# Four heads on one score bank, and two of sixteen coarse products read from a copy

**Profiler page.** One profiled execution on the slowest core, in us unless ns is written; L12 is line 12 of the kernel. 1 busy time (PEld: TensorE's weight loads), 2 busy tenths in 40 slices (PEclk: granted clock), 3 DMA queues, 4 the chain that ended last, 5 costly groups with the idle time before them and its releaser, 6 DMA issues. The chain is left out here.

```text
span 3607.3 us, 70834 instructions
## 1 busy us (share of the span) xinstructions
PE 3537.8 (98%) x26499; PEld 2022.3 (56%) x26499; DVE 3154.5 (87%) x5168; ACT 2539.5 (70%) x4751; POOL 704.1 (20%) x509
## 2 busy tenths in 40 slices
PE   5999999999999999999999999999999999999999
PEld 4998644455554444555545444555544455555898
DVE  7996888898888888888888889888888888883898
ACT  4664377777777777777777777777777777777565
POOL 5991100000000000000000000000000000001697
PEclk8999999999999999999999999999999999999999
DMA  3003512111111111111111111111111111120100
GB/s 138 19 19 134 155 35 42 34 28 36 37 34 28 37 36 34 28 36 37 34 28 34 38 33 27 37 35 35 26 37 36 33 28 35 43 59 23 40 19 22
DMA packets 282100, 148.59 MB, mean 41 GB/s; under 512 B 181792, under 2 KB 233408, under 8 KB 280768
## 3 DMA queue, kind: packets, MB, share of 16 engines
q1 hardware_dynamic: 276976, 140.37, 15.7%
q10 hardware_dynamic: 4816, 4.10, 0.4%
HBM read 106.79 MB, written 32.51 MB: 39 GB/s over the span
## 5 line engine op out<-in xcount | busy, mean ns | idle before, releaser
L1634 DVE TENSOR_REDUCE tops<-coarse 128x1 f32<-128x512 f32 x4024 | 2535.0, 682 | 286.8 <-PE coarse L1408 286.2
L1570 ACT ACTIVATE x_all<-fine 128x512 f32<-128x512 f32 x4096 | 2115.1, 602 | 760.8 <-PE fine L1442 760.7
L1408 PE MATMUL coarse<-key_a,slots 64*128 64x512 f32 (+1 forms) x4064 | 1433.5, 421 | 1.7 <-PEq L900 1.2
L1408 PEld LDWEIGHTS coarse<-key_a,slots 64*128 64x128 f32 (+1 forms) x4064 | 625.0, 185 | 893.5 <-DVE tops L1634 695.5
L1462 PE MATMUL o_ps<-x_all,values 128*17 128x512 f32 x8192 | 1078.0, 598 | 0.0
L1442 PE MATMUL fine<-slots,key_b 33*128 33x512 f32 (+1 forms) x3072 | 892.3, 402 | 0.0
L1442 PE MATMUL fine<-slots,key_a 48*128 48x512 f32 x2048 | 699.0, 419 | 0.0
L1442 PE MATMUL fine<-slots,area 64*128 64x512 f32 x2048 | 648.4, 394 | 0.0
L1442 PEld LDWEIGHTS fine<-slots,key_b 33*128 33x128 f32 (+1 forms) x3072 | 505.2, 187 | 57.7 <-ACT x_all L1570 1.7
L1442 PE MATMUL fine<-area,key_d 49*128 49x512 f32 x2048 | 411.2, 393 | 0.0
L1442 PEld LDWEIGHTS fine<-slots,area 64*128 64x128 f32 x2048 | 379.6, 186 | 33.9
(11 more groups left out here) (237 smaller groups left out, 3134.6 us busy)
## 6 DMA issues: line engine op xcount, KB each, us to landing
slots<-scratch_c_query SPq DMA_DIRECT2D x256, 64.0 KB, 2.0
slots<-scratch_c_query SPq DMA_DIRECT2D x124, 128.0 KB, 2.8
slots<-scratch_q SPq DMA_DIRECT2D x384, 32.0 KB, 1.8
slots<-scratch_q SPq DMA_DIRECT2D x128, 64.0 KB, 1.9
area<-scratch_q SPq DMA_DIRECT2D x128, 64.0 KB, 2.0
slots<-neg_max SPq DMA_DIRECT2D x512, 0.5 KB, 2.0
area<-neg_max SPq DMA_DIRECT2D x512, 0.5 KB, 2.0
x_all<-in_L_attn_X SPq DMA_DIRECT2D x4, 1024.0 KB, 12.5
```

The lines of the kernel that those rows point to most:

```text
L1408: return pe.matmul(bank, queries.coarse[head][t % queries.COARSE[head]][rows, q * P:(q + 1) * P], key_a[t // NQB % 2][rows, kb * 512:(kb + ...
L1570: act.activation(probs[:, ring(group - (slot == GROUP_BEFORE), slot), r, :], fine[slot % 2][:, r, :], ACT.Exp).then_inc(probs_ready, 1)
L1634: dve.tensor_reduce(tops[t % 2][:, head * QT + q, idx % KB:idx % KB + 1], coarse_bank(t, idx), AX.X, ALU.max).then_inc(tops_ready, 1)
```

**Timings so far.**

| | before |
|---|---|
| median of 3 runs | 3609.47 us (3608.14 to 3612.97) |
| profiled execution | 3609.12 us, span 3607.3 us |
| TensorE matmul busy | 3537.8 us (98%) |
| TensorE weight load busy | 2022.3 us (56%) |
| DVE busy | 3154.5 us (87%) |
| ACT busy | 2539.5 us (70%) |
| GpSimd busy | 704.1 us (20%) |
| mean granted TensorE clock | 0.994 |

**Task.**

```python
x = x + 0.5 * ffn(layernorm(x), w_gate, w_up, w_down)      # blockwise FP4 quantised products, silu(gate) * up
h = layernorm(x)
ctx = h @ We.T                                              # 4096 x 32
influence = einsum('bqe,bke->bqk', ctx, ctx)                # the same for every head
Q, K, V = heads(h @ Wq.T), heads(h @ Wk.T), heads(h @ Wv.T) # 16 heads of 16 channels
scores = einsum('bhqd,bhkd->bhqk', Q, K) / 4 + 0.1 * influence[:, None]
x = x + einsum('bhqk,bhkd->bhqd', softmax(scores), V).merge_heads() @ Wo.T
x = x + 0.5 * ffn(layernorm(x), w_gate, w_up, w_down)
```

**Change tried.** A step now has four heads, so there are 32. The influence part is computed once for four heads ("direct" and "crossed" products of the shared keys `key_c`), and each head is added by one product of 49 rows; the next three heads take the one before out and put their own in, as the second head did. A group (four key tiles of 128) goes in four segments of 7, 6, 7 and 6 waves. A product with V block takes one half r of one pair for four heads in place of both halves for two, and the halves now add up in PSUM, so `add_halves` goes. The low keys have one buffer a head in place of two, and are loaded in four pieces where the four heads change. Coarse queries have one buffer a head. The first coarse pass has 128 products in place of 64, and the lead before the loop is 16 in place of 8. Besides, ACT copies coarse products 4 and 12 of each sixteen to `top_copy`, and DVE reduces them from there, four and one turns later than their order.

```diff
-HEADS = 2
+HEADS = 4
+HEADS_OF_KEYS = 2
-RING = 8
+RING = 16
-LEAD = 8
-SEGMENTS = [("CfffffC", "ffffCfC"), ("CfffffC", "fCfCfff")]
-TILES_OF_SEGMENT = [(0, 3), (2, 1)]
-PARTS = [["keys", "cross", "low"], ["old", "new"]]
+LEAD = 16
+SEGMENTS = [("CfffffC", "fCffffC"), ("CffCff", "fCfffC"), ("CfffffC", "fCffCff"), ("CffffC", "fCfffC")]
+COPIED = {4: (4, 1), 12: (1, -1)}
+TILES_OF_SEGMENT = [(0, 6), (1, 7), (2, 4), (3, 5)]
+GROUP_BEFORE = (6, 7)
+FIRST_PARTS, NEXT_PARTS = ["direct", "crossed", "new"], ["old", "new"]
...
     def units(self):
-        units = [(0, head, q, r, kb) for head in range(HEADS) for q in range(QT) for kb in range(PIECES - 2) for r in range(2)]
-        return units + [(0, head, q, r, kb) for head in range(HEADS) for kb in range(PIECES - 2, PIECES) for q in range(QT) for r in range(2)]
+        units = [(0, head, q, r, kb) for head in range(HEADS_OF_KEYS) for q in range(QT) for kb in range(PIECES - 2) for r in range(2)]
+        units += [(0, head, q, r, kb) for head in range(HEADS_OF_KEYS) for kb in range(PIECES - 2, PIECES) for q in range(QT) for r in range(2)]
+        return units + [(0, head, q, r, kb) for head in range(HEADS_OF_KEYS, HEADS) for q in range(QT) for kb in range(PIECES) for r in range(2)]
...
+        def is_copied(n):
+            return FIRST_COPIES <= n < UNITS * STEPS and n % UNITS_IN_GROUP in COPIED
+        turns = sorted(range(UNITS * STEPS), key=lambda n: n + COPIED[n % UNITS_IN_GROUP][0] + 0.5 if is_copied(n) else n)
...
                 def wait_for_unit(t, idx):
...
-                    pe.wait_ge(tops_ready, UNITS * t + idx - COARSE + 1)
+                    before = UNITS * t + idx - COARSE
+                    if is_copied(before):
+                        pe.wait_ge(top_copied, copied_until[before + 1])
+                    else:
+                        pe.wait_ge(tops_ready, reduced_until[before])
...
+                    if what in ("direct", "crossed"):
                         rows = half_rows(r, 0, HALF)
-                        keys, query = key_c[rows, cols], queries.cross[half][rows, :]
+                        keys, query = key_c[rows, cols], (queries.direct if what == "direct" else queries.crossed)[half][rows, :]
                     else:
                         rows = half_rows(r, 0, LOW_ROWS)
-                        keys, query = (key_low[0][kp][rows, cols], queries.negated[half][rows, :]) if what == "old" else (key_low[1][kp][rows, cols], queries.low[1][half][rows, :])
+                        keys, query = (key_low[head - 1][rows, cols], queries.negated[head - 1][half][rows, :]) if what == "old" else (key_low[head][rows, cols], queries.low[head][half][rows, :])
...
-                    for r in range(2):
-                        for head in range(HEADS):
-                            kt, part = 2 * (2 * g + which) + r, HEADS * r + head
-                            last = pe.matmul(o_ps[32 * part:32 * part + DK + 1, :], v_all[:, head_of(s, head), kt, :], probs[:, ring(g, HEADS * head + which), r, :],
-                                             start=g == 0 and which == 0, stop=g == NG - 1 and which == 1)
+                    for head in range(HEADS):
+                        last = pe.matmul(o_ps[32 * head:32 * head + DK + 1, :], v_all[:, head_of(s, head), kt, :], tile_of(group, HEADS * chain + head, r)[0],
+                                         start=g == 0 and which == 0, stop=g == NG - 1 and which == VISITS - 1)
...
+                def copy_top(n):
+                    if is_copied(n):
+                        act.wait_ge(coarse_ready, n + 1)
+                        if copied_until[n] > 0:
+                            act.wait_ge(tops_ready, max(reduced_until[m] for m in range(n - UNITS_IN_GROUP, n) if is_copied(m)))
+                        act.activation(top_copy[:, :], coarse_bank(*divmod(n, UNITS)), ACT.Copy).then_inc(top_copied, 1)
...
-                        dve.wait_ge(coarse_ready, UNITS * t + idx + 1)
-                        dve.tensor_reduce(tops[t % 2][:, head * QT + q, idx % KB:idx % KB + 1], coarse_bank(t, idx), AX.X, ALU.max).then_inc(tops_ready, 1)
+                    if is_copied(n):
+                        dve.wait_ge(top_copied, copied_until[n + 1])
+                    else:
+                        dve.wait_ge(coarse_ready, n + 1)
+                    dve.tensor_reduce(tops[t % 2][:, head * QT + q, idx % KB:idx % KB + 1], top_copy[:, :] if is_copied(n) else coarse_bank(t, idx), AX.X, ALU.max).then_inc(tops_ready, 1)
```

**Effect.** The kernel now needs 11.0% more time.

The kernel after took 4008.54 us (4008.38 to 4008.69, 4 runs) against 3609.26 us before: a ratio of 1.110, with a 95% interval of 1.1086 to 1.1113. It is 399 us slower. A fall to 3544 us was forecast.

What follows compares the result with a forecast made beforehand. The prediction took TensorE to bound the attention loop. Saving 120 us of waves, less 43 us of early reductions, plus 9 us gave 86 us, or 3524 us; 20 us of new waits made 3544 us, range 3510 to 3595.

Steps and rivals of the forecast that it cites:

- TensorE sets the time of the loop, and two waves of 28 go, 120 us.: Attention loop, bound by TensorE: 26 waves replace 28 per four-head group, saving two of 0.24 us in 256 groups, 120 us.
- 72 more reductions before the loop cost 43 us.: Before the loop: larger first coarse pass and lead add 72 DVE reductions of 0.60 us, costing 43 us.
- The 9 us of coarse waves that leave the loop: In the loop: 36 waves fewer, because their coarse products move ahead of it, a gain of 9 us.
- DVE and ACT have room, 9.8 and 9.3 us in 10.8.: Per four-head group of 10.8 us: DVE's 16 reductions need 9.8 us, ACT's 18 exponentials and copies 9.3 us.
- 0.08 us of new waits in a group, 20 us in all.: In the loop: an allowance for new waits as margins shrink, 0.08 us per group, 20 us.
- the 86 us that the forecast's sum gave ahead of this allowance: Whole kernel: net gain of 120 - 43 + 9 = 86 us, or 3524 us, before new waits.
- a slow end in these segments: Short segments stall on banks DVE or ACT frees late, 0.5 us or more per group, 128 us: 3650 us; slower, chance 0.09.

**Why the prediction was wrong.**

The main cause: each of the two copies stands at a place in ACT's fixed order where it makes the next thing that TensorE needs late. The kernel took 4008.5 us. With both copies kept and each moved by one exponential in ACT's order, it took 3532.3 us, and with none 3578.6 us, against 3609 to 3612 us for the two-head kernel. So without copies the four-head change gains 34 us, and the copies in their places cost 430 us on top of that.

In the terms used here, a wave is two score products side by side on the two halves of the array, and a segment is six or seven waves and a block of products with V. A group is four segments and sixteen coarse products; ACT copies numbers 4 and 12 of these, counted from 0, from PSUM to SBUF. Each is the first coarse product of a six-wave segment.

The steps of the forecast:

- *TensorE sets the time of the loop, and two waves of 28 go, 120 us.* This held with the copies moved: segments of seven waves took 2.81 us and those of six 2.60, so four segments took 10.8 us, which is what was forecast; two groups of the two-head kernel took 11.3 us for the same work. In the kernel as it was changed it did not hold: ACT's order set the time of the six-wave segments.
- *72 more reductions before the loop cost 43 us.* They cost about 45: DVE's run of first reductions, from the first to the last, grew from 45.6 us (383.7 to 429.3 us) to 90.9 us (385.6 to 476.6 us). The 9 us of coarse waves that leave the loop for it were not measured apart.
- *DVE and ACT have room, 9.8 and 9.3 us in 10.8.* True as loads. With the copies moved DVE was busy 92% and ACT 86% of the loop.
- *0.08 us of new waits in a group, 20 us in all.* This step failed. The waits were 1.93 us a group: the six-wave segments took 3.59 and 3.54 us where 2.60 was possible. In the 247 groups with copies that is 477 us, and moving the copies gave back 476. With the copies moved the kernel was 80 us faster than the two-head kernel beside it, near the 86 us that the forecast's sum gave ahead of this allowance.

Both losses can be followed in the trace. For the first copy, ACT sat idle for 0.51 us waiting for the first score tile of the segment, with the copy standing behind that exponential. The copy started 1.55 us after its product, where 0.54 was possible. It ended at about 1502.7 us, and TensorE, which gives the same bank to the product three later, waited until 1502.79. For the second, the copy stood ahead of an exponential of the segment before. It needs a product that TensorE computes only after its V block, so ACT waited 0.72 us for it with that exponential behind it, and TensorE then waited for that exponential to give it the bank back. With only the first copy in its place the kernel took 3834.8 us, and with only the second 3780.8 us, 256 and 202 us above the kernel without copies. The Trainium skill, "PSUM — Partial Sum Buffer", section "Engine vs sequencer instructions", says that ScalarE's queue is strictly first in, first out; the trace agrees, since ACT idled 0.51 us ahead of an exponential while the product for the copy was there.

The forecast did see a slow end in these segments, with banks freed late by DVE or ACT, at a chance of 0.09 and 0.5 us a group. It reasoned from how much ACT had to do in 2.6 us. The amount was no obstacle: with the copies one place away the same 2.6 us held four exponentials and a copy. What decided was the order of each copy and the exponential beside it: TensorE needed the first copy sooner than the exponential ahead of it, and the exponential behind the second copy sooner than that copy. The forecast did not lay out that order. The place is in the diff: a second number of 1 puts a copy behind the first exponential of its own segment, and -1 puts one ahead of the last exponential of the segment before.

The copies are worth something when they stand right: 3532.3 against 3578.6 us, 46 us. The six-wave segments took 2.60 us with them and 2.69 without. The traces show where this comes from. The weights of the product that takes the copied bank are loaded 1.18 us after the copied product began, and 1.28 us after it when DVE frees the bank itself. Copy and reduction start alike, 0.53 to 0.54 us after the product, but the copy takes 0.60 us and the reduction 0.68. In two segments of 247 groups, 0.10 us makes 49 us, close to the 46. Besides, the copy holds the scores outside the three banks, so DVE can come to them later. No run separates the two effects.

**What to carry to other kernels.**

When an instruction is put into another engine's order, write down for that place what it waits for, what stands behind it, and which engine waits for that. Comparing loads tells nothing of it: here one place in ACT's order was worth about 1 us in every six-wave segment, at the same load. A copy that frees a bank belongs right behind the product that fills it and ahead of anything that waits for a later product. It should never stand ahead of work that the product's own engine needs before it gets there. When a kernel gets slower while all engines get idler, look for a wait that comes once in every period and count it: 39 waits in 39 periods named the cause here.

**What the runs showed of the hardware.**

- A reduction of 128x512 from the copy in SBUF took 676 ns and one from a PSUM bank 685 ns, so reading a copy saves DVE next to nothing. The Trainium skill, "VectorE: DVE Perf Modes", section "The perf-mode tier table (the rule you actually need)", lists `tensor_reduce` at 1x for fp32 whether it reads SBUF or PSUM; the two durations agree.
- DVE at 92% busy in the loop, with two of sixteen products read from a copy, hardly held TensorE back: waves came at TensorE's pace of about 0.23 us, and six-wave segments took 2.59 to 2.64 us. With three banks and no copy they took 2.69 us.
- ACT copied a 128x512 float32 bank in 594 to 598 ns, and DVE reduced one in about 684 ns. Where a bank has to come free for the product three later, the copy freed it 0.1 us sooner.
